# One attention kernel, three steps reordered at the end of each tile on VectorE and GpSimd

## The chip, the cores and the metric

The kernel runs on one core of a Trainium2 chip. The time is the device time of that core in microseconds (us), from launch to end. A core has five engines that run at once and meet through semaphores: TensorE (PE, with its weight loads as PEld), VectorE (DVE), ScalarE (ACT), GpSimd (POOL) and SyncE (SP, which here only issues DMAs). Each engine takes its instructions strictly in the order written.

## What is computed

Three layers follow each other on x (64 batches of 32 rows of 256): cross attention with 16 heads onto a context of 257 rows of 192 for each batch, local attention over a window of five rows, and a layer of eight experts of which each row uses one. Everything is float32.

```python
x = x + xattn(layernorm(x), ctx_768, mask, Wq, Wk, Wv, Wo)     # softmax over 257 keys, 16 heads of 16
x = x + local_attn(layernorm(x), Wq, bq, Wk, bk, Wv, bv)       # keys s-2 .. s+2 of the same batch
x = x + ffn(layernorm(x), Wr, br, W1, b1, W2, b2, W3, b3)      # expert = argmax(x @ Wr + br), gelu(gelu(x W1) W2) W3
```

## The kernel before

The first 410 us are the two attentions. The 2048 rows of x are 16 tiles T of 128 rows, and each tile holds four batches, k = 0 to 3. Every engine runs its own loop over T and k (`over_tiles`): T = -1, 0 and 1 written out, T = 2 to 13 in a hardware loop, T = 14 and 15 written out. The experts come after that and are not touched.

For each batch n = 4T + k, PE computes the scores (L1442), weighs the values of batch n - 1 (L1456), computes the keys of batch n + 1 (L1423), turns the first half of the probabilities (`transpose_probs(n, 0)`, L1470, into the bank ps_p), computes the values of batch n + 1 (L1431) and turns the second half (`transpose_probs(n, 1)`, again into ps_p). DVE adds the mask and finds the row minimum (L1040), finishes batch n - 1 (L1050 to L1057) and copies the first half out of ps_p (`copy_probT`, L1062). ACT takes the exponentials (L815), copies keys and values, and copies the second half out of ps_p (L827). POOL keeps a column of the probabilities (`keep_last_prob`, L657), splits the context of batch n + 2 into two parts (`split_ctx`, L644), places queries (L649) and shifts the context of batch n + 3 (L637).

The steps of whole tiles are threaded through this. In the slot k = 3 of tile T two chains meet, which the change touches:

- The rows for tile T + 2. DVE takes the moments of the x rows (`moments_of(0, T + 2, xt)`: L1024, then L1027 after a wait for L1024), POOL makes the reciprocal deviation (`scale_of(0, T + 2)`: L663, then L665), DVE normalises (`normalise(0, T + 2, ...)`, L1031, from xt to xn1, which raises xn1_done), and PE turns xn1 in slot k = 0 of tile T + 1 (`turn_next_rows`, L1515), right after that slot's scores and ahead of all its other work. SP waits for xn1_done too, before it loads the next x rows and, behind them, a context.
- The local attention of tile T - 1. PE computes its values (L1497), DVE adds their bias and scales the logits (`add_value_bias`, called from DVE's `middle`: L1079, L1080, which raises m_emptied), POOL shifts the band of allowed keys by a column of them (L694, band_shifted, which raises band_done), and DVE masks the local scores (`mask_local_scores`, called from DVE's `end`: L1072). ACT takes their exponentials in the next slot, ahead of that slot's own.

Three waits tie these to PE. `transpose_probs(n, 1)` overwrites ps_p and so waits for `copy_probT`:

```python
                    pe.wait_ge(p_copied[0], n + 1)     # L1466
```

`turn_next_rows` waits for the normalised rows:

```python
                pe.wait_ge(xn1_done, T + 2)            # L1513
```

And `keys` waits for `split_ctx` (split_done, L1419). What DVE and POOL do and in which order is written out by hand in their `iteration` functions. There the moments and the normalising exist in k = 3 for T = 0 to 13, and the local attention's steps for T = 1 to 15.

## Time and profile before

| | |
|---|---|
| median of 3 runs | 723.63 us (723.39 to 724.21) |
| the profiled execution | 723.63 us, of which its span, first to last instruction, is 721.9 us |
| PE busy | 695.3 us, 96% of the span |
| DVE busy | 469.1 us, 65% |
| ACT busy | 451.1 us, 62% |
| POOL busy | 425.4 us, 59% |
| mean granted clock of TensorE | 0.986 of full speed |

Busy time is the time in which an instruction was under way on the engine, and consecutive instructions overlap a little. A share says nothing about which wait ends last in a stage, which has to be read from the chain of work and from the timeline of that stage. The chain that ended last is 91% PE.

### The profile page before, as it was taken

What the parts mean: (1) busy time and instruction counts of PE and PEld (TensorE: products, weight loads), DVE (VectorE), ACT (ScalarE), POOL (GpSimd) and SP (SyncE); (2) the same over time, 40 slices, a digit from 0 to 9 for tenths busy, and PEclk for the clock granted to TensorE, in tenths of its full rate; (3) what the DMA queues carried; (4) which work ended last, traced back from release to release, by engine and by line L of the source; (5) the groups of instructions that cost most, each with busy time, mean ns of one, the idle gap of its engine ahead of it and who ended that gap; (6) DMA issues with size and microseconds to landing.
All of it is one profiled execution on the core that took longest, in us unless ns stands there. A gap on an engine that the chain in (4) does not pass through costs nothing.

```text
span 721.9 us, 26603 instructions
## 1 busy us (share of the span) xinstructions
PE 695.3 (96%) x9305; PEld 586.4 (81%) x9306; DVE 469.1 (65%) x1416; ACT 451.1 (62%) x1073; POOL 425.4 (59%) x578
## 2 busy tenths in 40 slices
PE   8999999999999999999999848999999999999996
PEld 7888888888888888888888737888888888888885
DVE  4466777777777766777777669999952990268000
ACT  4656666666666666666666344575756666575754
POOL 6476565656565656556665114677766676767553
PEclk9999999999999999999999978999999999999999
DMA  7433233322333343434322904239033531271000
GB/s 213 113 86 83 68 82 97 88 80 75 97 92 80 80 95 82 93 80 95 88 80 79 372 31 161 96 98 316 23 103 117 190 118 45 83 237 58 30 7 1
DMA packets 55985, 74.21 MB, mean 103 GB/s; under 512 B 6557, under 2 KB 41662, under 8 KB 55936
## 3 DMA queue, kind: packets, MB, share of 16 engines
q1 hardware_dynamic: 49792, 60.63, 29.7%
q0 software_dynamic: 2944, 8.13, 3.5%
q10 hardware_dynamic: 3200, 4.80, 1.8%
q8 instruction: 30, 0.49, 0.3%
q14 instruction: 19, 0.16, 0.1%
HBM read 67.17 MB, written 7.27 MB: 103 GB/s over the span
## 4 chain that ended last, share of the span: by engine, by line
PE 91%; DVE 3%; ACT 2%; issue 1%; POOL 1%; DMA 1%; SPq 0%; POOLq 0%; ACTq 0%; DVEq 0%
PE ps_s L1788 18%; PE ps_kv L1423 12%; PE ps_kv L1431 11%; PE ps_p L1470 8%; PE ps_o L1456 6%; PE ps_s L1442 6%; PE ps_o L1802 4%; PE ps_p L1736 4%; PE ps_kv L1736 4%; PE ps_s L1768 3%; PE ps_m L1579 2%; PE ps_m L1524 2%; PE ps_m L1583 2%; PE ps_m L1497 2%; PE ps_s L1796 1%
## 5 line engine op out<-in xcount | busy, mean ns | idle before, releaser
L1040 DVE CUSTOM_DVE_ANT_0 prob<-ps_s,mask_add 128x257 f32<-128x257 f32 x256 | 94.8, 422 | 73.9 <-PE ps_s L1442 73.9
L815 ACT ACTIVATE prob<-prob,neg_max 128x257 f32<-128x257 f32 x256 | 111.2, 500 | 43.9 <-DVE neg_max L1040 42.2
L1396 DVE TENSOR_TENSOR w<-w_raw,w 128x512 fp32r<-128x512 f32 x112 | 106.4, 953 | 3.7
L1393 DVE CAST w<-w_raw 128x512 fp32r<-128x512 f32 x94 | 66.2, 705 | 58.9 <-DMA w_raw<-in_L_ffn_W_dram 58.9
L644 POOL TENSOR_TENSOR ctx_parts<-ctx_raw,ctx_parts 128x512 fp32r<-128x512 f32 x64 | 82.8, 1294 | 24.7 <-ACT ctx_parts L810 22.9
L1788 PE MATMUL ps_s<-w,h_hi 128*128 x368 | 91.6, 400 | 1.2 <-ACT h_hi L946 0.8
L1431 PE MATMUL ps_kv<-wkv_hi,ctx_parts 128*128 128x256 f32 x512 | 84.6, 293 | 0.6 <-ACT kT L819 0.5
L1423 PE MATMUL ps_kv<-ctx_parts,wkv_hi 128*128 128x256 f32 x512 | 84.2, 292 | 0.2 <-POOL ctx_parts L644 0.2
L1788 PEld LDWEIGHTS ps_s<-w,h_hi 128*128 128x128 f32 x368 | 67.5, 187 | 18.9 <-issue 4.2
L657 POOL COPY last_prob<-prob 128x4 f32<-128x4 f32 x64 | 12.1, 189 | 119.0 <-ACT prob L815 112.6
L1470 PE MATMUL ps_p<-ident,prob 128*128 128x128 f32 x512 | 80.6, 276 | 1.2 <-DVE probT L1062 1.1
L823 ACT COPY v<-ps_kv 128x512 f32<-128x512 f32 x64 | 37.5, 587 | 70.4 <-PE ps_kv L1431 70.4
L752 POOL TENSOR_TENSOR h_lo<-h,h_hi 128x512 fp32r<-128x512 f32 x46 | 63.3, 1377 | 25.7 <-ACT h_hi L933 21.0
L1423 PEld LDWEIGHTS ps_kv<-ctx_parts,wkv_hi 128*128 128x128 f32 x512 | 69.2, 189 | 2.6 <-issue 0.4
L1431 PEld LDWEIGHTS ps_kv<-wkv_hi,ctx_parts 128*128 128x128 f32 x512 | 69.5, 190 | 2.1 <-ACT kT L819 1.3
L637 POOL TENSOR_TENSOR ctx_raw<-ctx_raw,last_ctxT 128x512 f32<-128x512 f32 x64 | 69.6, 1087 | 1.2 <-DMA ctx_raw<-in_ctx_turned_dram 1.2
L1470 PEld LDWEIGHTS ps_p<-ident,prob 128*128 128x128 f32 x512 | 60.3, 141 | 9.3 <-ACT prob L815 3.3
L920 ACT COPY lqk<-ps_s 128x512 f32<-128x512 f32 x23 | 13.5, 587 | 74.3 <-PE ps_s L1788 74.3
L1062 DVE COPY probT<-ps_p 128x512 f32<-128x512 f32 x64 | 43.9, 686 | 16.4 <-PE ps_p L1470 15.5
L929 ACT ACTIVATE h<-ps_s,bias_cols 128x128 f32<-128x128 f32 x176 | 50.2, 368 | 4.7 <-issue 3.8
L1456 PEld LDWEIGHTS ps_o<-v,probT 128*32 128x32 f32 x4096 | 41.4, 110 | 12.0 <-issue 12.0
L756 POOL TENSOR_TENSOR h_lo<-x3n,h_hi 128x512 fp32r<-128x512 f32 x22 | 30.5, 1385 | 32.0 <-ACT h_hi L969 32.0
(250 smaller groups left out, 1503.1 us busy)
## 6 DMA issues: line engine op xcount, KB each, us to landing
w_raw<-in_L_ffn_W_dram SPq DMA_DIRECT2D x24, 1024.0 KB, 7.3
ctx_raw<-in_ctx_turned_dram SPq DMA_DIRECT2D x63, 256.0 KB, 3.4
mask_add<-mask_dram SPq DMA_DIRECT2D x64, 128.5 KB, 3.3
rows_dram<-x3n ACTq DMA_DIRECT2D x16, 256.0 KB, 4.3
w_raw<-in_L_ffn_W_dram SPq DMA_DIRECT2D x8, 512.0 KB, 3.5
xt<-in_x_dram SPq DMA_DIRECT2D x16, 128.0 KB, 2.0
xr<-in_x_dram SPq DMA_DIRECT2D x16, 128.0 KB, 2.3
slot_x<-rows_dram,slot_ids POOLq DMA_INDIRECT x23, 4.0
```

Source lines behind the costliest of these rows:

```text
L637: g.tensor_tensor(ctx_raw[:, b, :, :], ctx_raw[:, b, :, :], last_ctxT[:, :, bass.ds(n, 1)].to_broadcast([P, 2, JM]), ALU.subtract).then_in ...
L644: g.tensor_tensor(ctx_parts[:, b % 2, 2:4, :], ctx_raw[:, b, :, :], ctx_parts[:, b % 2, 0:2, :].bitcast(F32), ALU.subtract).then_inc(split ...
L752: g.tensor_tensor(h1_parts[LO][:, fs, :], h1[:, fs, :], h1_parts[HI][:, fs, :].bitcast(F32), ALU.subtract).then_inc(h1_done, 1)
L815: a.activation(prob[:, g, :], prob[:, g, :], ACT.Exp, bias=neg_max[:, g:g + 1], scale=-1.0).then_inc(exp_done, 1)
L1040: d.tensor_tensor_reduce(prob[:, r, :], ps_s[r][:, 0:J], mask_add[:, k, :], -(HD ** -0.5), 3.0e38, ALU.add, ALU.min, neg_max[:, r:r + 1]). ...
L1393: d.tensor_copy(w[:, b, HI, part], raw[:, b, part]).then_inc(rounded, 1)
L1396: last = d.tensor_tensor(w[:, b, LO, part], raw[:, b, part], f32(w[:, b, HI, part]), ALU.subtract)
L1423: last = t.matmul(ps_kv[:, half * JM:(half + 1) * JM], w[:, 0, r, half * P:(half + 1) * P], ctx_parts[:, buffer, c, :], start=(i == 0), st ...
L1431: last = t.matmul(ps_kv[:, jt * D:(jt + 1) * D], ctx_parts[:, buffer, c, jt * P:(jt + 1) * P], w[:, 1, r, :], start=(i == 0), stop=(i == 4))
L1456: last = t.matmul(ps_o[h * S:(h + 1) * S, g * BLOCK:(g + 1) * BLOCK], probT[:, jt, g * P + h * S:g * P + (h + 1) * S], v[:, k % 2, jt, g / ...
L1470: last = t.transpose(ps_p[:, g * P:(g + 1) * P], prob[:, g, jt * P:(jt + 1) * P], ident[:, :])
L1788: last = t.matmul(ps_z2[:, :], h1_parts[hp][:, f, :], weight(w2, (2 * e + half) % RING, wp, f % 4 * F2, F2), start=(hp == HI and wp == HI ...
```

## The change

On DVE, in slot k = 3, `middle` (the value bias of the local attention) moves ahead of the moments of the next rows, and `end` (the local scores' masking) moves ahead of their normalising. On POOL, in the same slot, the shift of the band moves from behind `keep_last_prob` and `scale_of` to ahead of both. Nothing is added or taken away, and PE, ACT and SP keep their order.

```diff
@@ POOL, iteration
                 for k in range(BT):
                     n = BT * T + k
+                    if k == 3 and has_out:
+                        pool.wait_ge(m_emptied, turn(T, 6) + 1)
+                        alone(pool)
+                        g.tensor_scalar(band_shifted[:, :], band[:, :], lv[:, KEY_BIAS:KEY_BIAS + 1], None, ALU.add).then_inc(band_done, 1)
                     if in_tiles(T):
                         keep_last_prob(n, k)
                     if k == 3 and next_rows(T):
                         scale_of(0, T + 2)
-                    if k == 3 and has_out:
-                        pool.wait_ge(m_emptied, turn(T, 6) + 1)
-                        alone(pool)
-                        g.tensor_scalar(band_shifted[:, :], band[:, :], lv[:, KEY_BIAS:KEY_BIAS + 1], None, ALU.add).then_inc(band_done, 1)
@@ DVE, iteration
+                    if k % 2:
+                        middle(T, k)
                     if k == 3 and next_rows(T):
                         dve.wait_ge(x_in, 16 * (T + 3))
                         moments_of(0, T + 2, xt[:, :])
-                    if k % 2:
-                        middle(T, k)
                     if in_tiles(T):
                         copy_probT(n)
+                    end(T, k)
                     if k == 3 and next_rows(T):
                         normalise(0, T + 2, xt[:, :], xn1[:, :], xn1_done)
-                    end(T, k)
```

On DVE, in slot k = 3 of tile 1 (the loop over T = 2 to 13 has the same piece), stats and moments are the next rows' and xn is xn1:

```order
-L1024 BN_STATS stats<-xt 128x6
-L1027 BN_AGGR moments<-stats 128x2
 L1079 TENSOR_TENSOR lv<-ps_m,bv_rows 128x265
 L1080 TENSOR_SCALAR own_logits<-ps_m,spread 128x8
-L1062 COPY probT<-ps_p 128x512
-L1031 TENSOR_SCALAR xn<-xt,moments,rstd 128x256
+L1024 BN_STATS stats<-xt 128x6
+L1027 BN_AGGR moments<-stats 128x2
+L1062 COPY probT<-ps_p 128x512
 L1072 ISA lprob,lneg_max<-ps_m,band_shifted 128x128
 L1072 ISA lneg_max 128x1
+L1031 TENSOR_SCALAR xn<-xt,moments,rstd 128x256
```

The two instructions of the moments now stand between the value bias and the copy of probT, where they stood ahead of both, and the normalising has become the last instruction of the slot. The copy itself has the same neighbours otherwise.

On POOL, in the same slot of tile 1:

```order
-L657 COPY last_prob<-prob 128x4
-L663 TENSOR_SCALAR var_eps<-moments 128x1
-L665 TENSOR_TENSOR rstd<-var_eps,neg_half 128x1
-L694 TENSOR_SCALAR band_shifted<-band,lv 128x128
+L690 TENSOR_SCALAR band_shifted<-band,lv 128x128
+L657 COPY last_prob<-prob 128x4
+L663 TENSOR_SCALAR var_eps<-moments 128x1
+L665 TENSOR_TENSOR rstd<-var_eps,neg_half 128x1
 L644 TENSOR_TENSOR ctx_parts<-ctx_raw,ctx_parts 128x512
```

The shift of the band now stands first, the reciprocal deviation third and fourth, and the split of the context (L644) directly behind the reciprocal deviation.

## Rows read from the trace of the kernel before

**Rows 1.** The page's chain that ended last, shares by engine.
```profile
PE 91%; DVE 3%; ACT 2%; issue 1%; POOL 1%; DMA 1%; SPq 0%; POOLq 0%; ACTq 0%; DVEq 0%
```

**Rows 2.** Windows: stretch, its length, then each engine's busy us (instructions), clock, DMA.
```profile
196.00:220.50 24.50, 24.50 (x479) 20.80 (x478) 17.69 (x73) 16.39 (x37) 14.71 (x24) 1.00 0.31 86
```

**Rows 3.** Waits of PE and PEld, 50 to 420 us: total, times, longest.
```profile
PE ps_p L1470 <- DVE probT L1062: 1.1, 2, 0.8
...
PEld ps_p L1470 <- ACT prob L815: 3.3, 15, 0.3
```

**Rows 4.** Timeline of DVE, tile 8, slot k = 3 and after: start, duration, instruction, idle.
```profile
209.72 0.42 DVE L1024 BATCH_NORM_STATS2 stats<-xt 128x6 f32<-128x256 f32 x1
210.28 0.18 DVE L1027 BATCH_NORM_AGGREGATE moments<-stats 128x2 f32<-128x6 f32 x1
210.75 0.44 DVE L1079 TENSOR_TENSOR lv<-ps_m,bv_rows 128x265 f32<-128x265 f32 x1 [0.28 <-PE ps_m L1497]
211.10 0.22 DVE L1080 TENSOR_SCALAR own_logits<-ps_m,spread 128x8 f32<-128x8 f32 x1
211.23 0.68 DVE L1062 COPY probT<-ps_p 128x512 f32<-128x512 f32 x1
211.83 0.48 DVE L1031 TENSOR_SCALAR xn<-xt,moments,rstd 128x256 f32<-128x256 f32 x1
212.35 0.29 DVE L1072 CUSTOM_DVE_ANT_0 lprob<-ps_m,band_shifted 128x128 f32<-128x128 f32 x1
...
213.89 0.43 DVE L1040 CUSTOM_DVE_ANT_0 prob<-ps_s,mask_add 128x257 f32<-128x257 f32 x1 [1.24 <-PE ps_s L1442]
```

**Rows 5.** Timeline of PE, tile 8 slot k = 3 into tile 9.
```profile
212.05 0.29 PE L1431 MATMUL ps_kv<-wkv_lo,ctx_parts 128*128 128x256 f32 x1
212.17 0.60 PE L1470 MATMUL ps_p<-ident,prob 128*128 128x128 f32 x4
212.70 0.69 PE L1442 MATMUL ps_s<-kT,qd 32*64 32x257 f32 x16
213.32 0.44 PE L1515 MATMUL ps_m<-ident,xn 128*128 128x128 f32 x2
...
215.64 0.81 PE L1470 MATMUL ps_p<-ident,prob 128*128 128x128 f32 x4
```

**Rows 6.** Timeline of POOL, tile 8, slot k = 3.
```profile
210.16 0.19 POOL L657 COPY last_prob<-prob 128x4 f32<-128x4 f32 x1 [2.29 <-ACT prob L815]
210.66 0.22 POOL L663 TENSOR_SCALAR var_eps<-moments 128x1 f32<-128x1 f32 x1 [0.32 <-DVE moments L1027]
210.97 0.57 POOL L665 TENSOR_TENSOR rstd<-var_eps,neg_half 128x1 f32<-128x1 f32 x1
211.53 0.64 POOL L694 TENSOR_SCALAR band_shifted<-band,lv 128x128 f32<-128x128 f32 x1
212.13 1.31 POOL L644 TENSOR_TENSOR ctx_parts<-ctx_raw,ctx_parts 128x512 fp32r<-128x512 f32 x1
213.40 0.39 POOL L649 TENSOR_TENSOR qd<-q,head_mask 128x128 f32<-128x128 f32 x1
```

**Rows 7.** Timelines of tile 1, slot k = 1: DVE's copy.
```profile
52.16 0.68 DVE L1062 COPY probT<-ps_p 128x512 f32<-128x512 f32 x1
```

**Rows 8.** The same slot on PE, which waited for that copy.
```profile
52.29 0.28 PE L1431 MATMUL ps_kv<-wkv_lo,ctx_parts 128*128 128x256 f32 x1
52.89 0.66 PE L1470 MATMUL ps_p<-ident,prob 128*128 128x128 f32 x4 [0.32 <-DVE probT L1062]
```

**Rows 9.** Timeline of POOL, tile 0, slot k = 0: deviation, then split.
```profile
12.82 0.57 POOL L665 TENSOR_TENSOR rstd<-var_eps,neg_half 128x1 f32<-128x1 f32 x1
13.36 1.27 POOL L644 TENSOR_TENSOR ctx_parts<-ctx_raw,ctx_parts 128x512 fp32r<-128x512 f32 x1
```

**Rows 10.** The same slot on DVE: the normalising that needs that deviation.
```profile
13.61 1.18 DVE L1031 TENSOR_SCALAR xn<-xt,moments,rstd 128x256 f32<-128x256 f32 x1
```

**Rows 11.** Line L1031, 100 to 420 us: count, least, median and longest ns.
```profile
L1031 DVE TENSOR_SCALAR xn<-xt,moments,rstd x11: 477/482/491, 113.8 to 358.9; 128x256 f32<-128x256 f32 x11
```

## The prediction

> **What bounds the kernel now.** I read the chain that ended last first: it is 91% PE [rows 1]. Then the windows, for one tile of the attention loop: PE is busy for 24.50 of 24.50 us at the full granted clock, while DVE, ACT and POOL have 7 to 10 us to spare [rows 2]. So in this stage a tile lasts as long as PE's own queue, and the other engines cost nothing until PE waits for one. The table of waits says where that is near: between 50 and 420 us the turning of probabilities waited for DVE's copy of probT only twice, 1.1 us in all, and PE's weight loads waited for ACT's exponentials 15 times, 3.3 us in all [rows 3]. The first is a wait that DVE normally just avoids. The second is slack of another kind: PE reaches the turning a little early once per tile, so a delay ahead of it is partly hidden there. Last I read the timelines of the three engines around the slot k = 3 of tile 8 [rows 4 to 6], since the change acts in that slot alone. All clock times below are of that tile.
>
> **How often.** Moments and normalising are moved against the local attention's steps only where both exist, in tiles 1 to 13: 13 times. In tiles 14 and 15 only POOL's order changes.
>
> **Part A: the moments go behind the value bias.** Before, DVE took the moments at 209.72 to 210.46 and then still stood idle for 0.28 us until PE's local values were there, at 210.75 [rows 4]. The moments were free: they filled a wait. After, DVE waits through that time (the values come from PE, whose order is the same), does the value bias at 210.75 and 211.10, and only then the moments, in front of the copy of probT. The copy started at 211.23. The pair costs its first start to its second, 0.56 us, plus the second's own slot, between 0.10 (if it overlaps its successor by 0.08 to 0.09, as L1080 and L1062 overlap) and 0.18 (its duration) [rows 4]: 0.66 to 0.74, and I take 0.68. The copy then starts at 211.91 and ends, 0.68 later, at 212.59.
>
> PE wants ps_p back at 212.17 for the second turning [rows 5]. One earlier case shows what a late copy does: it ended at 52.16 + 0.68 = 52.84 [rows 7] and PE began at 52.89, 0.05 later, with 0.66 us for the four turnings instead of 0.60, because the weights could not be loaded ahead [rows 5, 8]. So PE begins at 212.64 or 212.65, 0.48 late, and loses 0.06 more: 0.54 us per tile. The cover that hid the copy until now was 212.17 - (211.91 + 0.05) = 0.21 us; the pair is three times as long. Nothing on PE's queue gives this back: the following scores, at 212.70, come 0.54 later, and every engine that answers them moves along. 13 x 0.54 = 7.0 us. Bounds: without the reload and with the short slot 0.46 - 0.06 = 0.40 (5.2 us), with the long one 0.60 (7.8 us).
>
> **Part B: the deviation and the normalising come later.** POOL sees a semaphore of DVE about 0.20 us after the instruction's end (210.28 + 0.18 = 210.46, then L663 at 210.66) [rows 4, 6]. The value bias ends at 211.32, so the band's shift starts at 211.52, almost where it started before (211.53), and takes 0.60 until the next can start. Then keep_last_prob, from 212.13, whose slot I put at 0.2 to 0.3 from its duration of 0.19; then L663 near 212.4, L665 0.31 later, and 0.56 after that the split of the context, near 213.28 (the spacings are those of rows 6). The moments, finished by 211.97, are no longer what L663 waits for. The deviation itself ends near 213.29, where it used to end at 211.54.
>
> DVE has by then finished the local masking (about 212.51 to 212.88) and waits. It sees the deviation 0.2 us after its end, near 213.5, but POOL has already begun the split, which takes 1.31 us, to 214.59 [rows 6]. What does the normalising cost beside it? Two kinds of rows answer. In tiles where POOL's shorter shift of the band runs beside it, 0.48 us (11 times, 477 to 491 ns) [rows 11]. And in tile 0 exactly the coming sequence stands in the trace: the deviation ended at 13.39, the split began at 13.36, the normalising began at 13.61 and took 1.18 us, to 14.79, which is 0.16 after the split's end at 14.63 [rows 9, 10]. Tile 8 has the same 0.14 behind the band's shift (212.17, then 212.31) [rows 4, 6], so the 0.48 is itself an operation that waited for POOL. I take the wait to POOL's end plus 0.16: the normalising ends near 214.75 and PE can turn the rows at 214.80.
>
> The Trainium skill, page "SBUF — State Buffer", section "Who interferes with whom", gives the same reading a rule: VectorE in a mode that uses both ports, which a float32 tensor_scalar from SBUF to SBUF can enter, and GpSimd share one port pair, and whoever starts first holds it for the whole instruction while the other stands still. By that rule part B costs as worked out here; by the 0.48 us of the later rows taken as a plain duration it would cost nothing, and the sum would be 730.6 us.
>
> PE wants to turn the rows at 213.32 [rows 5], and with part A's 0.54 at 213.86. So it waits 214.80 - 213.86 = 0.94 us. Of this, 0.21 comes back in the same slot: the turning at 215.64 lasted 0.81 instead of 0.60 because it waited for exponentials that follow from the scores [rows 5], and the scores stand ahead of the new wait. The mask of these scores is itself pushed by the late normalising, to about 214.67 from 213.89 + 0.54 = 214.43, but the exponentials still come before PE, which is now 0.94 later. Net 0.73 us per tile, 13 x 0.73 = 9.5 us. Bounds: nothing if the normalising runs at 0.48 (it ends at 213.98, PE waits 0.17 and gets it back in the 0.21), and 0.94 each, 12.2 us, if nothing is given back.
>
> **What costs nothing, and under which cover.** keep_last_prob ends near 212.32 instead of 210.35; DVE needs it for the next mask at 213.89 or later. The split ends at 214.59 instead of 213.44; its keys come on PE a good microsecond after the turned rows, so after 214.80 they don't wait, and if part B's wait did not exist the cover would still be some 0.3 us. SP sees xn1_done 2.4 us later and loads x rows and one context that much later; both are wanted only in slots k = 1 and k = 3 of the next tile. The masking of local scores moves from 212.35 to about 212.51, and ACT's exponentials of it stand behind its own copy out of ps_p, which follows PE's second turning: neither gain nor loss. In tiles 14 and 15 the band's shift waits for the value bias as before, and keep_last_prob falls behind it, with over a microsecond before DVE asks.
>
> **The sum.** 723.63 us is the profiled execution's own time, 1.73 above its span, and also the median of the runs. 723.63 + 7.0 + 9.5 = 740.1 us.
>
> **Rivals.**
> - The normalising is not held up by the split (for instance it gets in between two POOL instructions): only part A, 723.63 + 7.0 = 730.6 us. For it speak the 11 rows at 0.48 us, against it the 1.18 us of tile 0, whose sequence is the coming one. 11%.
> - The normalising loses to the next POOL instruction as well. The placing of queries (0.39) starts before the split has ended, 0.04 us earlier in rows 6; if DVE had to wait for its end too, each tile would lose some 0.35 more, 4.6 us: 744.7 us. Against it stands tile 0, where DVE came in at the end of the split. 5%.
> - Not slower: the copy of probT has room for the moments. This decides at 0.21 us: if the pair's 0.56 us between its two starts is mostly a wait that shrinks in the new place, so that the pair takes no more than that, part A is gone, the deviation is early too, and with part B hidden in the 0.21 of the exponentials the time is 723.6 us. Against it: the second instruction reads what the first one writes, and the first alone lasts 0.42 [rows 4]. 4%, of which 1 point for a gain, since nothing that PE waits for comes earlier in the tile.
>
> **How the numbers follow.** The forecast with both parts has 80%, and its own range is 5.2 + 6.5 = 11.7 to 7.8 + 12.2 = 20.0 us more, 735.3 to 743.6 (6.5 for a part B of 0.5 per tile, if POOL gets to the deviation 0.2 us sooner than I think). To leave out no more than 2 in 10 the range reaches down to the first rival and a little up: 730 to 745 us. A measurement of this kernel tells about 0.2% (1.4 us) from no change; by that bound faster has 1%, the same 3%, slower 96%.
>
> **What would show it.** In the changed kernel PE's second turning of slot k = 3 waits for DVE's copy of probT in 13 tiles, by about 0.4 us of idle time; the turning of rows (L1515) waits for DVE's normalising in 13 tiles, by about 0.9; the normalising lasts about 1.2 us and begins 0.2 behind the split; the turning after it (215.64 in the old trace) is back at 0.60 us. A tile lasts 25.8 instead of 24.5 us. It would be wrong if the granted clock in the loop fell below 1.00, if the copy of probT got ahead, or if the normalising stayed at half a microsecond.

## The result, and the profile of the changed kernel

| | before | after |
|---|---|---|
| median | 723.92 us (723.39 to 724.35, 6 runs) | 736.71 us (736.43 to 737.02, 6 runs) |
| ratio | | 1.0183, 95% interval 1.0173 to 1.0194 |
| profiled execution | 723.63 us, span 721.9 | 736.44 us, span 734.7 |
| tile 8 of the loop, 215.61 to 241.14 in after | 24.52 us | 25.53 us |
| mean of the tiles T = 2 to 12 | 24.51 us | 25.55 us |

The changed kernel is 12.8 us slower. The forecast was 740.1 us, 16.5 slower, and the range held the result. The page of the changed kernel, its busy times and the shares of the chain that ended last:

```profile
PE 695.1 (95%) x9305; PEld 584.9 (80%) x9306; DVE 479.8 (65%) x1416; ACT 454.0 (62%) x1073; POOL 425.7 (58%) x578
...
PE 83%; DVE 7%; POOL 3%; issue 3%; ACT 2%; DMA 1%; POOLq 0%; ACTq 0%; SPq 0%; DVEq 0%
```

PE's work is the same (695.1 us, 695.3 before), and DVE is busy 10.7 us longer with the same instructions. PE's share of the chain fell from 91% [rows 1] to 83%, and DVE and POOL took it over: PE now waits in the loop. The windows show it, stretch, length and then PE, PEld, DVE, ACT, POOL busy, clock and DMA, for the tile that answers to [rows 2]:

```profile
215.61:241.14 25.53, 24.63 (x481) 20.81 (x479) 18.72 (x73) 16.66 (x37) 14.64 (x24) 1.00 0.31 82
```

0.90 us of a tile are idle on PE, where there was none, still at the full granted clock. The waits of PE between 50 and 430 us name two releasers, in us, times and longest:

```profile
PE ps_m L1515 <- DVE xn L1031: 7.4, 13, 0.7
...
PE ps_p L1470 <- DVE probT L1062: 5.4, 15, 0.8
```

The second row includes the two waits of [rows 3] (1.1 us in all); the other 13 make 4.3 us, 0.33 each. The normalising's line, whole kernel (count, least, median and longest ns):

```profile
L1031 DVE TENSOR_SCALAR xn<-xt,moments,rstd x16: 412/1348/1353, 4.8 to 372.4; 128x256 f32<-128x256 f32 x16
```

Against 0.48 us in the loop before [rows 11] the same instruction now lasts 1.35. The timeline of tile 8 (as the prediction counts, the eighth from T = 0, so T = 7; the same tile in every experiment below), slot k = 3, shows both chains. Its clock is 5.99 us ahead of that of [rows 4 to 6]. Each row has start, duration, instruction and, in brackets, the idle time before it:

```profile
216.74 0.44 DVE L1079 TENSOR_TENSOR lv<-ps_m,bv_rows 128x265 f32<-128x265 f32 x1 [0.94 <-PE ps_m L1497]
...
217.22 0.42 DVE L1024 BATCH_NORM_STATS2 stats<-xt 128x6 f32<-128x256 f32 x1
...
217.52 0.64 POOL L690 TENSOR_SCALAR band_shifted<-band,lv 128x128 f32<-128x128 f32 x1 [3.65 <-DVE own_logits L1080]
...
217.90 0.69 DVE L1062 COPY probT<-ps_p 128x512 f32<-128x512 f32 x1
...
218.10 0.19 POOL L657 COPY last_prob<-prob 128x4 f32<-128x4 f32 x1
218.25 0.22 POOL L663 TENSOR_SCALAR var_eps<-moments 128x1 f32<-128x1 f32 x1
...
218.55 0.57 POOL L665 TENSOR_TENSOR rstd<-var_eps,neg_half 128x1 f32<-128x1 f32 x1
...
218.65 0.66 PE L1470 MATMUL ps_p<-ident,prob 128*128 128x128 f32 x4 [0.33 <-DVE probT L1062]
...
219.09 1.27 POOL L644 TENSOR_TENSOR ctx_parts<-ctx_raw,ctx_parts 128x512 fp32r<-128x512 f32 x1
219.16 1.35 DVE L1031 TENSOR_SCALAR xn<-xt,moments,rstd 128x256 f32<-128x256 f32 x1 [0.36 <-POOL rstd L665]
...
219.32 0.69 PE L1442 MATMUL ps_s<-kT,qd 32*64 32x257 f32 x16
...
220.56 0.44 PE L1515 MATMUL ps_m<-ident,xn 128*128 128x128 f32 x2 [0.55 <-DVE xn L1031]
...
222.89 0.60 PE L1470 MATMUL ps_p<-ident,prob 128*128 128x128 f32 x4
```

The copy of probT now stands between the moments and the masking, where it stood between the value bias and the normalising. Read the rows from the back. PE turns the rows at 220.56, 0.05 after the normalising's end at 220.51. That end is 0.15 behind the split's (219.09 + 1.27 = 220.36), which is the tile 0 case of [rows 9, 10] again. The split stands directly behind the deviation, and the deviation stands behind the band's shift and with it behind the value bias, which needs PE's values (L1497). Put on the old clock, PE turns the rows at 214.57 instead of 213.32: 1.25 us late. The last row is the turning that waited for exponentials in [rows 5]; it is back at 0.60 us, which returns 0.21. A tile costs 1.25 - 0.21 = 1.04 us more, and the starts of L1497 in tiles 1 and 14 are 332.11 us apart, against 318.68 before: 13.43 us for 13 tiles.

The other 0.6 us came back behind the loop. There, TensorE's granted clock fell once in the profiled execution of the kernel before and not in that of the one after. The 4 us that start with the same work, in before, then in after, by windows:

```profile
408.00:412.00 4.00, 4.00 (x71) 3.84 (x59) 1.70 (x7) 0.04 (x1) 0.00 (x0) 0.57 1.04 392
```

```profile
421.40:425.40 4.00, 3.58 (x83) 3.13 (x84) 1.96 (x8) 0.29 (x2) 0.00 (x0) 1.00 1.05 394
```

Both come behind some 1.5 us of idle PE. The control below, whose attentions are those of the kernel before, kept the clock at 1.00 in the same place (408 to 414 us), so this fall does not come from the attention code. Why the same idle time brought the clock to half speed (2.4 to 1.2 GHz) in one of them and not in the others was not tried. The stretch from L1497 of tile T = 14 to the end took 340.9 us in before and 340.3 in after, and 338.3 to 343.7 in the kernels below, so totals are less sharp than tiles.

### The profile page after: what moved, and what is told of

Its sections match the earlier page's. It is cut to its first block, busy times and chain, and to the rows that moved or that the text cites. A ratio compares the mean times of both kernels' runs of the same rounds, so it can differ in the third digit from the quotient of the medians.

```text
span 734.7 us, 26603 instructions
## 1 busy us (share of the span) xinstructions
PE 695.1 (95%) x9305; PEld 584.9 (80%) x9306; DVE 479.8 (65%) x1416; ACT 454.0 (62%) x1073; POOL 425.7 (58%) x578
## 4 chain that ended last, share of the span: by engine, by line
PE 83%; DVE 7%; POOL 3%; issue 3%; ACT 2%; DMA 1%; POOLq 0%; ACTq 0%; SPq 0%; DVEq 0%
PE ps_s L1788 18%; PE ps_kv L1423 12%; PE ps_kv L1431 8%; PE ps_p L1470 6%; PE ps_o L1456 6%; PE ps_s L1442 4%; PE ps_o L1802 4%; PE ps_p L1736 4%; PE ps_kv L1736 4%; PE ps_s L1768 3%; DVE xn L1031 2%; PE ps_m L1579 2%; PE ps_m L1524 2%; PE ps_m L1497 2%; PE ps_m L1583 2%
## 5 line engine op out<-in xcount | busy, mean ns | idle before, releaser
L644 POOL TENSOR_TENSOR ctx_parts<-ctx_raw,ctx_parts 128x512 fp32r<-128x512 f32 x64 | 82.4, 1287 | 31.1 <-ACT ctx_parts L810 29.3
L1470 PE MATMUL ps_p<-ident,prob 128*128 128x128 f32 x512 | 78.4, 275 | 5.4 <-DVE probT L1062 5.4
```

What stands on the lines that cost most here:

```text
L644: g.tensor_tensor(ctx_parts[:, b % 2, 2:4, :], ctx_raw[:, b, :, :], ctx_parts[:, b % 2, 0:2, :].bitcast(F32), ALU.subtract).then_inc(split ...
L1470: last = t.transpose(ps_p[:, g * P:(g + 1) * P], prob[:, g, jt * P:(jt + 1) * P], ident[:, :])
```

## The experiments

All changed kernels below read the expert's number for PE (in the experts' stage, behind the attentions) through a bounded load. The control has only that. They are compared with the kernel before on the same chip; "tile" is the mean distance from one start of L1497 to the next, for T = 2 to 12, where the clock stayed at 1.00: 24.51 us in before.

**The control.**

```diff
-pe.reg_load(expert_in[q], slot_expert_int[0:1, bass.ds(i, 1)])
+pe.reg_mov(expert_in[q], pe.value_load(slot_expert_int[0:1, bass.ds(i, 1)], min_val=0, max_val=E - 1))
```

> A base for the others. It is the kernel before, with one difference in the experts' stage, which all experiments share: PE's load of a slot's expert number goes through a bounded load and a register move instead of a plain load, two or three more PE instructions in each of 23 slots that issue no work. Every theory expects the attention loop as in the kernel before (24.5 us a tile), and a total of 723.9 us, at most 2 us more if those instructions stand on PE's path.

723.6 us against 723.43 (ratio 1.0002, 0.9992 to 1.0012), tile 24.54. The other load costs nothing, and the differences below belong to their own edits.

**Part A undone.** The changed kernel with the moments back ahead of the value bias, so that the copy of probT is on time.

```diff
+                    if k == 3 and next_rows(T):
+                        dve.wait_ge(x_in, 16 * (T + 3))
+                        moments_of(0, T + 2, xt[:, :])
                     if k % 2:
                         middle(T, k)
-                    if k == 3 and next_rows(T):
-                        dve.wait_ge(x_in, 16 * (T + 3))
-                        moments_of(0, T + 2, xt[:, :])
```

> The changed kernel with DVE's moments back ahead of the value bias, so that the copy of probT is on time; the late masking order (end ahead of the normalising) and POOL's new order stay. Theory 1 (the two waits overlap): the normalising ends when POOL's split ends, at a moment that hangs on the value bias and POOL's order alone, so PE gets the rows at the same moment; it no longer waits for the copy (0.63 us a tile), but waits 1.25 instead of 0.62 for the rows, and gets 0.21 back at the exponentials: 13 x 1.04 = 13.5 more than the base, as the changed kernel (736.7). Theory 2 (the two waits add, as the prediction summed them): the 0.63 goes away, 13 x 0.42 = 5.5 more, 729.4.

737.09 us (ratio 1.0189, 1.0172 to 1.0206), tile 25.56: as slow as the full change. The waits of PE, 50 to 430 us, and PE's turning of rows in tile 8:

```profile
PE ps_m L1515 <- DVE xn L1031: 15.3, 13, 1.3
...
PE ps_p L1470 <- DVE probT L1062: 1.1, 2, 0.8
```

```profile
220.58 0.44 PE L1515 MATMUL ps_m<-ident,xn 128*128 128x128 f32 x2 [1.18 <-DVE xn L1031]
```

The 13 late copies are gone, and their time has gone into the wait for the normalising, 1.18 us instead of 0.55. The two waits are not two costs: the second ends at a moment that doesn't depend on the first.

**POOL's order alone, and DVE's order alone**, each put into the kernel before. The edits are POOL's half and DVE's half of the change.

```diff
@@ POOL, iteration: POOL's order alone
+                    if k == 3 and has_out:
+                        pool.wait_ge(m_emptied, turn(T, 6) + 1)
...
                     if in_tiles(T):
                         keep_last_prob(n, k)
                     if k == 3 and next_rows(T):
                         scale_of(0, T + 2)
-                    if k == 3 and has_out:
-                        pool.wait_ge(m_emptied, turn(T, 6) + 1)
...
@@ DVE, iteration: DVE's order alone
+                    if k % 2:
+                        middle(T, k)
                     if k == 3 and next_rows(T):
                         dve.wait_ge(x_in, 16 * (T + 3))
                         moments_of(0, T + 2, xt[:, :])
-                    if k % 2:
-                        middle(T, k)
                     if in_tiles(T):
                         copy_probT(n)
+                    end(T, k)
                     if k == 3 and next_rows(T):
                         normalise(0, T + 2, xt[:, :], xn1[:, :], xn1_done)
-                    end(T, k)
```

> The kernel before with POOL's change alone: the band's shift first, DVE in its old order, so the normalising stands ahead of the local masking. Theory 1: the deviation is as late as in the changed kernel, the normalising starts 0.07 behind the split and ends with it, and the local masking queues behind it; PE's turning of rows needs both, since the masking empties ps_m: wait 1.5 a tile, less 0.21: 13 x 1.32 = 17.2 more than the base, 741.1, slower than the changed kernel although only a part of it is there. Theory 2 (a part costs at most what the whole costs): 5 to 10 more, 729 to 734.

> The kernel before with DVE's change alone, POOL in its old order (keep, deviation, band's shift, split). Theory 1 (every wait follows from who is queued behind whom; PE gets the rows when the last of the chain is done): the moments end at the value bias plus 0.9, so the deviation ends near 213.04 on tile 8's clock of the kernel before, the band's shift near 213.65, the local masking after it, and the normalising starts inside the split and ends with it, near 215.05, against 213.32 when PE wants the rows: 1.78 - 0.21 = 1.57 a tile, 13 x 1.57 = 20.4 more, 744. So each half of the change alone would cost more than both together. Theory 2 (parts add up to the whole, and POOL's part costs some 19): nothing is left for DVE's part, 724 to 726.

743.35 us (741.12 to 746.31; ratio 1.0264, 1.0243 to 1.0284), tile 25.82; and 749.37 us (747.71 to 754.16; ratio 1.0377, 1.0337 to 1.0417), tile 26.10. Each half alone costs more than both together. With POOL's half alone, DVE still has its old order, normalising ahead of masking. Its timeline of tile 8:

```profile
222.52 1.34 DVE L1031 TENSOR_SCALAR xn<-xt,moments,rstd 128x256 f32<-128x256 f32 x1 [1.26 <-POOL rstd L665]
...
223.78 0.28 DVE L1072 CUSTOM_DVE_ANT_0 lprob<-ps_m,band_shifted 128x128 f32<-128x128 f32 x1
...
224.20 0.43 PE L1515 MATMUL ps_m<-ident,xn 128*128 128x128 f32 x2 [1.46 <-DVE lneg_max L1072]
```

So PE's turning of rows has a second condition: it writes ps_m, and the masking must have read the local scores there. With DVE's half alone, DVE's masking waits for a band that POOL shifts only behind the deviation, and the normalising stands behind that masking:

```profile
224.22 1.27 POOL L644 TENSOR_TENSOR ctx_parts<-ctx_raw,ctx_parts 128x512 fp32r<-128x512 f32 x1
224.44 0.29 DVE L1072 CUSTOM_DVE_ANT_0 lprob<-ps_m,band_shifted 128x128 f32<-128x128 f32 x1 [1.26 <-POOL band_shifted L694]
224.66 0.97 DVE L1031 TENSOR_SCALAR xn<-xt,moments,rstd 128x256 f32<-128x256 f32 x1
...
225.69 0.62 PE L1515 MATMUL ps_m<-ident,xn 128*128 128x128 f32 x2 [1.08 <-DVE xn L1031]
```

The expected steps per tile (1.32 and 1.57) were met at 1.31 and 1.58. The totals ran over by 2 to 5 us. In each of the two traces the granted clock fell behind the wait in 3 of the 13 tiles, which last 27.4 to 27.5 us, 1.4 to 1.6 more.

**Only the value bias ahead of the moments**, in the kernel before; the normalising stays ahead of the masking, and POOL is untouched.

```diff
+                    if k % 2:
+                        middle(T, k)
                     if k == 3 and next_rows(T):
                         dve.wait_ge(x_in, 16 * (T + 3))
                         moments_of(0, T + 2, xt[:, :])
-                    if k % 2:
-                        middle(T, k)
```

> The kernel before with the value bias ahead of the moments, and nothing else: part A of the prediction by itself. The copy of probT is late by 0.63 us a tile (0.49 of wait, 0.06 for weights not loaded ahead, 0.08 before the scores). The normalising starts during the band's shift, gets in behind it and ends near 213.80, before PE wants it at 213.95. Theory: 13 x 0.63 = 8.2 more, 731.7. Rival (the deviation, now behind the late moments, is too late as well): up to 13 x 1.5 = 19.5 more, 743.

735.56 us (ratio 1.0168, 1.0151 to 1.0185), tile 25.46, that is 0.95 more a tile and not 0.63. The expectation's forecast counted the late copy alone. Its rival, a deviation that comes too late as well, is what shows, by way of the band. Tile 8:

```profile
218.46 0.66 POOL L694 TENSOR_SCALAR band_shifted<-band,lv 128x128 f32<-128x128 f32 x1
218.50 0.47 DVE L1031 TENSOR_SCALAR xn<-xt,moments,rstd 128x256 f32<-128x256 f32 x1 [0.48 <-POOL rstd L665]
...
219.09 1.26 POOL L644 TENSOR_TENSOR ctx_parts<-ctx_raw,ctx_parts 128x512 fp32r<-128x512 f32 x1
219.31 0.29 DVE L1072 CUSTOM_DVE_ANT_0 lprob<-ps_m,band_shifted 128x128 f32<-128x128 f32 x1 [0.33 <-POOL band_shifted L694]
...
219.74 0.43 PE L1515 MATMUL ps_m<-ident,xn 128*128 128x128 f32 x2 [0.24 <-DVE lneg_max L1072]
```

The late moments make the deviation and with it the band late, and the second condition of L1515 (ps_m read out) bites again. The normalising tells something else: it began 0.04 behind the band's shift and ended at 218.97, 0.15 ahead of that instruction's end. So here, in all 13 tiles, the band's shift does not hold it. In the kernel before it does: there the normalising begins 0.29 to 0.31 behind the band's shift and ends 0.14 to 0.15 after it in all 13 tiles, shorter where it began later, as in [rows 4, 6]. The same instruction took 0.41 us at 4.83 us of that trace, where nothing ran on POOL.

**A small instruction between the deviation and the split**, in the changed kernel, to give DVE time to get in.

```diff
+                    if k == 3 and next_rows(T):
+                        g.tensor_copy(spacer[:, :], neg_half[:, :])    # 128x1
                     if in_tiles(T) and exists(T, k + 2):
                         split_ctx(*later(T, k, 2))
```

> The changed kernel with one tiny POOL instruction (a copy of 128x1 into a scratch column, of no use to the result) between the deviation and the split in slot k = 3. Theory 1 (the normalising loses to the split by a start that is 0.07 us too late, and stands still until the split ends): it now comes in ahead of the split, lasts about 0.4 us instead of 1.35, is done at about the time PE wants it, and only the late copy is left: 13 x 0.63 = 8.2 more than the base, 732.1. Rival (the normalising is slow or late for another reason than who starts first): no change against the changed kernel, or 13 x 0.2 = 2.6 more, 736.7 to 739.3.

735.78 us (ratio 1.0169, 1.0152 to 1.0186), tile 25.67. A miss of 3.7 us. The tile is 0.12 longer than in the changed kernel; the total is lower all the same because this kernel's stretch behind the loop is the shortest of all, 338.3 us. Tile 8:

```profile
219.93 0.19 POOL L699 COPY spacer<-neg_half 128x1 f32<-128x1 f32 x1
220.02 1.48 DVE L1034 TENSOR_SCALAR xn<-xt,moments,rstd 128x256 f32<-128x256 f32 x1 [0.35 <-POOL rstd L666]
220.07 1.27 POOL L645 TENSOR_TENSOR ctx_parts<-ctx_raw,ctx_parts 128x512 fp32r<-128x512 f32 x1
```

The normalising now began 0.05 ahead of the split, and still ended 0.16 behind it. So the order of the starts in the trace is not what decides at such a distance.

**More room: the placing of queries between the deviation and the split.** Once in the changed kernel, once together with part A undone.

```diff
                     if k == 3 and next_rows(T):
                         scale_of(0, T + 2)
+                    if has_q and k == 3:
+                        if in_tiles(T):
+                            pool.wait_ge(s_filled, BT * T + k + 1)
+                        place_queries(k)
                     if in_tiles(T) and exists(T, k + 2):
                         split_ctx(*later(T, k, 2))
...
-                    if has_q and k >= 1:
+                    if has_q and k in (1, 2):
```

> The changed kernel with one POOL step swapped in slot k = 3: the placing of queries (0.39 us) ahead of the split instead of behind it. The spacer of 0.19 us in the run before was too short: the normalising started 0.05 ahead of the split and still ended with it. Where it started 0.35 ahead of the end of another POOL instruction (the band's shift in the kernel before) it came in right behind that. Theory 1 (DVE has to be under way some 0.2 us before POOL's next instruction starts): with 0.39 us of cover the normalising ends near 213.65 on tile 8's clock, PE does not wait for it, and only the late copy is left: 13 x 0.63 = 8.2 more, 731.8. Theory 2 (once late the normalising loses to the split whatever lies between): 736 to 737 or, with a wait longer by 0.36, 741.

> The changed kernel with both remedies: DVE's moments back ahead of the value bias, and POOL's placing of queries ahead of the split. The masking ahead of the normalising and the early shift of the band stay. Theory 1: the copy is on time, the normalising ends near 213.65 where PE wants the rows at 213.32, so 0.38 of wait less 0.21 that comes back, plus up to 0.1 for the later split: 13 x 0.17 to 0.3 = 2.2 to 3.9 more, 725.8 to 727.5. If the additive sum were right, this would be the kernel before: 723.6.

731.59 us (ratio 1.0111, 1.0095 to 1.0128), tile 25.17; and 727.5 us (ratio 1.0048, 1.0031 to 1.0065), tile 24.77. The first of them, tile 8:

```profile
217.01 0.40 POOL L649 TENSOR_TENSOR qd<-q,head_mask 128x128 f32<-128x128 f32 x1
217.08 0.48 DVE L1035 TENSOR_SCALAR xn<-xt,moments,rstd 128x256 f32<-128x256 f32 x1 [0.36 <-POOL rstd L665]
...
217.37 1.32 POOL L644 TENSOR_TENSOR ctx_parts<-ctx_raw,ctx_parts 128x512 fp32r<-128x512 f32 x1
217.88 0.44 PE L1519 MATMUL ps_m<-ident,xn 128*128 128x128 f32 x2
```

Begun 0.29 ahead of the split, the normalising takes 0.48 us and PE's products wait for it nowhere. It does not look free of POOL here either: in every tile of the loop it began 0.07 behind the placing of queries and ended 0.15 behind that one's end (217.41), as it does with the split in the changed kernel, and 0.48 is more than the 0.41 without POOL. It stands behind an instruction of 0.40 us instead of one of 1.27. What is left is part A by itself: 0.65 a tile, close to the 0.63 by which tile 8's scores are late in the changed kernel (213.33 instead of 212.70 on the old clock). With part A undone as well, 0.25 a tile is left, so undoing it gives back 0.40 here. PE waits 4.1 us in 13 times for the normalising, which the late deviation delays, and then for the split, which now comes later. Tile 8 of this second kernel:

```profile
214.56 1.33 POOL L644 TENSOR_TENSOR ctx_parts<-ctx_raw,ctx_parts 128x512 fp32r<-128x512 f32 x1
...
215.17 0.74 PE L1460 MATMUL ps_o<-v,probT 128*32 128x17 f32 x64
...
215.94 0.74 PE L1427 MATMUL ps_kv<-ctx_parts,wkv_hi 128*128 128x256 f32 x4
```

The keys (L1427) start 0.05 after the split's end (215.89), and 0.77 after the start of L1460 instead of 0.70, in all 13 tiles.

**The split as two instructions of half the width**, at k = 3 of the changed kernel.

```diff
+                if b == 1 and halved:
+                    g.tensor_tensor(ctx_parts[:, b % 2, 2:3, :], ctx_raw[:, b, 0:1, :],
+                                    ctx_parts[:, b % 2, 0:1, :].bitcast(F32), ALU.subtract)
+                    g.tensor_tensor(ctx_parts[:, b % 2, 3:4, :], ctx_raw[:, b, 1:2, :],
+                                    ctx_parts[:, b % 2, 1:2, :].bitcast(F32), ALU.subtract).then_inc(split_done, 1)
+                    return
```

> The changed kernel with POOL's split of slot k = 3 written as two instructions of 256 columns instead of one of 512, in unchanged order. Theory 1 (the normalising stands still for the one POOL instruction that got there first, and comes in between two): it starts 0.07 behind the first half as before, and ends with the first half plus 0.15, so lasts 0.7 to 0.8 us instead of 1.35; PE gets the rows before it wants them, a tile takes 25.16 us as with the queries first, 731.6. Theory 2 (it stands still as long as POOL is busy at all, or the two share the memory by proportion): 1.35 us or more, a tile of 25.5, 736.7.

732.68 us (ratio 1.0121, 1.0104 to 1.0138), tile 25.16:

```profile
216.95 0.73 POOL L645 TENSOR_TENSOR ctx_parts<-ctx_raw,ctx_parts 128x256 fp32r<-128x256 f32 x1
217.02 0.81 DVE L1037 TENSOR_SCALAR xn<-xt,moments,rstd 128x256 f32<-128x256 f32 x1 [0.36 <-POOL rstd L671]
...
217.64 0.78 POOL L647 TENSOR_TENSOR ctx_parts<-ctx_raw,ctx_parts 128x256 fp32r<-128x256 f32 x1
217.88 0.44 PE L1521 MATMUL ps_m<-ident,xn 128*128 128x128 f32 x2
```

DVE was held 0.15 beyond the end of the first half (217.68) and not by the second. What it stands behind is one instruction of POOL, not the work, and the wait is as long as that instruction.

**The copy of probT ahead of the moments**, in the changed kernel: a repair of part A at the cost of part B.

```diff
                     if k % 2:
                         middle(T, k)
+                    if in_tiles(T):
+                        copy_probT(n)
                     if k == 3 and next_rows(T):
                         dve.wait_ge(x_in, 16 * (T + 3))
                         moments_of(0, T + 2, xt[:, :])
-                    if in_tiles(T):
-                        copy_probT(n)
```

> The changed kernel with the copy of probT ahead of the moments (value bias, copy, moments, masking, normalising). The copy is on time again. But the moments end 0.60 later, now later than POOL asks for them, so the deviation ends near 213.64 on tile 8's clock of the kernel before, the split starts at once and ends at 214.88, and the normalising ends near 215.03: wait 1.76, back 0.21, 1.55 a tile: a period of 26.07 us, 723.6 + 20.2 = 743.8. If TensorE's clock falls in some tiles as it did in the two runs with waits of 1.1 to 1.5 us (at 1.37 us for each such tile, 3 tiles each), up to 748. Rival (the late copy is what costs, as part A of the prediction): 729.4.

761.66 us (ratio 1.0532, 1.0501 to 1.0564), far over the expected 743.8 to 748. PE in tile 8, and the windows around it (with the clock third from the end):

```profile
233.95 0.44 PE L1515 MATMUL ps_m<-ident,xn 128*128 128x128 f32 x2 [1.67 <-DVE xn L1031]
234.32 0.99 PE L1456 MATMUL ps_o<-v,probT 128*32 128x17 f32 x64
235.24 1.22 PE L1423 MATMUL ps_kv<-ctx_parts,wkv_hi 128*128 128x256 f32 x4
```

```profile
234.00:236.00 2.00, 2.00 (x69) 1.79 (x70) 1.97 (x12) 1.71 (x4) 1.16 (x2) 0.62 0.30 75
236.00:238.00 2.00, 2.00 (x12) 2.00 (x11) 0.32 (x2) 0.22 (x1) 0.19 (x1) 0.53 0.81 213
```

Behind an idle 1.67 us the granted clock is near half, and PE's next instructions take 0.99 and 1.22 us where they take 0.74 and 0.71 at the full clock. The tile lasts 27.5 us, and 10 of the 13 tiles are like it; the other 3 last 26.0 to 26.2, near the 26.07 that was expected. Tile 0, which has no local attention and was left alone by the original change, is also hit here: L1515 waits 1.9 us there, the granted clock between 40 and 50 us is 0.83, and the loop starts 3.7 us later.

**The same, with PE kept busy** by 12 unneeded turnings of the identity into an unused part of ps_m, ahead of the wait for the rows, from T = 2 on.

```diff
+                if not (isinstance(T, int) and T < 2):
+                    for _ in range(12):
+                        t.transpose(ps_m[:, 2 * P:3 * P], ident[:, :], ident[:, :])
                 pe.wait_ge(xn1_done, T + 2)
```

> The kernel of the run with the copy first (761.7 us), whose tiles last 27.5 us where the waits alone account for 26.07, and in whose trace the granted clock falls to half for about 2 us right behind PE's wait of 1.67 us for the normalised rows. The one difference: from tile 2 on, PE turns an identity matrix 12 times (0.11 us each, into unused columns of ps_m) ahead of that wait, so that 1.3 of the 1.67 us are filled with work of no use to the result. Theory 1 (the extra 1.4 us a tile is the clock, which falls because PE stands still that long): the clock stays at 1.00, a tile lasts 26.1 us, 723.6 + 20.2 = 743.8. Theory 2 (the extra time is another wait): no change, 761, or 12 x 0.1 more.

749.29 us (ratio 1.0351, 1.0333 to 1.0369). Of the 5.5 us above the expectation 3.7 are tile 0's, which it had left out; the rest lies behind the loop (343.7 us in its trace). PE in tile 8, and that tile's window:

```profile
226.04 1.53 PE L1515 MATMUL ps_m<-ident 128*128 128x128 f32 x12
227.79 0.44 PE L1518 MATMUL ps_m<-ident,xn 128*128 128x128 f32 x2 [0.22 <-DVE xn L1031]
```

```profile
222.34:248.41 26.07, 25.85 (x492) 22.09 (x491) 18.67 (x73) 16.53 (x37) 14.65 (x24) 1.00 0.33 81
```

The rows come no sooner, but the clock stays at 1.00 and a tile lasts 26.07. So of the 3 us a tile of the experiment before, 1.55 was the wait and 1.4 the clock that fell behind it.

**A try at less than before**: PE's queries (L1524) ahead of the turning of probabilities in k = 0, in the kernel before, so that PE has work while the exponentials are still missing (the 0.81 in [rows 5]).

```diff
+                    if k == 0 and has_q:
+                        queries(T)
                     if in_tiles(T):
                         transpose_probs(n, 0)
-                    if k == 0 and has_q:
-                        queries(T)
```

> A try at a faster kernel, from the kernel before: in slot k = 0 PE computes the queries (1.07 us for 8 products) ahead of the first turning of the probabilities instead of behind it, so that its 0.21 us of waiting for exponentials is covered. The queries then wait about 0.1 for DVE's copy of the turned rows, and DVE's copy of probT and all behind it comes 0.8 later, with the output rows of slot k = 1 just behind. Gain of 0.1 to 0.2 in 12 tiles if DVE's later steps stay hidden: 721.5 to 722.5; a loss of up to 0.3 a tile, 727, if PE then waits for attnT.

728.57 us (ratio 1.0071, 1.0054 to 1.0088), tile 24.81: slower by the 0.3 a tile of the expectation's bad case, and by 0.7 us more ahead of tile 1. PE's new wait between 50 and 430 us:

```profile
PE ps_m L1579 <- DVE attnT L1160: 3.6, 13, 0.4
```

The turning comes later, and with it DVE's queue and the attention output that PE wants later. None of the variants was faster than the kernel before.

**One rule for all of them.** PE's L1497 starts both chains and L1515 ends them, so the distance of their starts in tile 8 is the measure. Before it is 213.32 - 209.62 = 3.70 us. What exceeds this is the delay, and 0.21 of it comes back at the exponentials if PE waited at L1515, behind the scores. If PE didn't wait there, the delay is ahead of the scores, and nothing comes back. The last column is the tile less 24.51, from unrounded means.

| | distance | delay | gives for a tile | measured |
|---|---|---|---|---|
| the full change | 4.95 | 1.25 | 1.04 | 1.04 |
| part A undone | 4.94 | 1.24 | 1.03 | 1.04 |
| POOL's order alone | 5.23 | 1.53 | 1.32 | 1.31 |
| DVE's order alone | 5.49 | 1.79 | 1.58 | 1.58 |
| spacer | 5.07 | 1.37 | 1.16 | 1.16 |
| copy first, kept busy | 5.45 | 1.75 | 1.54 | 1.55 |
| value bias first alone | 4.70 | 1.00 | 0.79 | 0.95 |
| queries first | 4.35 | 0.65 | 0.65 | 0.65 |
| split halved | 4.41 | 0.71 | 0.71 | 0.65 |
| queries first, part A undone | 4.08 | 0.38 | 0.17 | 0.25 |

Three stand out. With the value bias first alone (0.79 for 0.95) less comes back: PE's weight loads still wait for exponentials 9 times, 1.6 us in all, where the full change has no such wait left and the kernel before had 15 [rows 3]. With the split halved (0.71 for 0.65) 0.65 of the delay is ahead of the scores, as with the queries first, and the 0.06 on top, which lies behind them, can come back. In the last row (0.17 for 0.25) the keys' wait for the late split, 0.07, comes on top.

## Why the prediction was right, and where it was not

- **What bounds the loop, and how often**: right. PE had no idle time, the waits that the change brought lengthened the tile but for the 0.21 that came back, and there are 13 of each.
- **Part A, the late copy**: its mechanism was right, its term in the sum was not. The copy started at 217.90 (211.91 on the old clock, as predicted), PE's second turning was late by 0.49 (0.48 predicted) and lasted 0.66. The scores were late by 0.63 instead of 0.54; the rest is mostly the gap ahead of their weight load, 0.25 us instead of 0.17, for which the trace names no releaser. But the 7.0 us booked for it are not its own. The undoing of part A gave 737.09 us, so in this kernel it costs nothing: it lies inside part B's wait, which ends 0.05 after the normalising however late PE gets there. The prediction had the two in the right relation when it took part B's wait from the due time already moved by 0.54, so its sum of 1.27 a tile was the end of the chain all the same (214.80 - 213.32 - 0.21); what failed is that it presented them as two prices. By that sum, a reader would have repaired the copy and hoped for 7 us. Only where the normalising stands behind a short instruction (queries first) does the copy cost by itself, 0.65 a tile, of which undoing it gave back 0.40.
- **Part B, the order of events**: right in every releaser. The normalising was held by the split, as in tile 0, and the second turning in k = 0 came back from 0.81 to 0.60.
- **Part B, its size**: this term made most of the 3.4 us by which the time was forecast too high. PE was predicted to turn the rows at 214.80 and did so at 214.57. The split started at 213.10 instead of 213.28, since keep_last_prob took a slot of 0.15 us (218.10 to 218.25) where I put 0.2 to 0.3, and L665 came 0.30 and the split 0.54 after it (0.31 and 0.56 assumed). The split lasted 1.27, not 1.31. Together that is 0.23 a tile, 3.0 us. PE's own wait was 0.55 and not 0.94, since it also came to the rows later than the 213.86 of the sum; that did not move the time at which they were ready. Another 0.6 us came back behind the loop, which no term of the prediction held, and the median before was 0.3 above the 723.63 that the sum started from.
- **The deviation's latency**: I let DVE see the deviation 0.2 us after its end and start the normalising 0.2 behind the split. It started 0.04 after the deviation's end (219.16 against 219.12), only 0.07 behind the split's start. The 0.2 came from tile 0 [rows 9, 10], where DVE was still masking until the normalising began and so tells nothing of a latency. This did not change the end, which follows the split's, but it put the outcome much closer to the first rival than the prediction knew.
- **The reading of the 0.48 us** as "itself an operation that waited for POOL": borne out in the kernel before, where the normalising ended 0.14 to 0.15 after the band's shift in all 13 tiles, and with the queries first, where it ended 0.14 to 0.16 after the queries. With the value bias first alone it began only 0.04 behind the band's shift, took 0.47 and ended before it. Why the band's shift did not hold it there is open.
- **The rivals.** "Only part A" (730.6) did not come about, but giving the normalising room made it: 731.59. "Loses to the next POOL op too" did not happen: the normalising ended at 220.51, inside the placing of queries (220.31, 0.45 us). "Not slower" fell with the first wait.
- **What costs nothing**: right for keep_last_prob, for the split's keys and for SP. The masking was called neither gain nor loss. In the full change it is, but POOL's half alone and the value bias alone showed that it is a condition of L1515, through ps_m. The prediction followed three waits of PE into this chain, and this fourth one was missing.

The Trainium skill's rule, page "SBUF — State Buffer", section "Who interferes with whom", is that whoever issues first gets the shared pair for the whole instruction while the other fully blocks. The split in two agrees (the wait shrank with the instruction), and so do the band's shift in the kernel before and the queries placed first. Two runs do not agree if the starts in the trace are taken for the claim: with the value bias first alone the normalising started 0.04 us behind the band's shift and was not held, and with the spacer it started 0.05 ahead of the split and lost. Starts that close don't show who issued first.

## What to carry to other kernels

When an edit moves several steps of one chain, price the moment at which the chain's last step releases the bottleneck engine, once, from the instruction that starts the chain, and don't add up the waits on the way: undoing the first of two waits here gave back nothing. Before a scalar-sized result is handed to VectorE, look at what GpSimd runs directly behind it: a long instruction there can triple the time of the one that needed the result (0.48 to 1.35 us here), and with a useful piece of GpSimd work of 0.4 us between them it stood behind that short piece instead. And a bottleneck engine's wait can have a second price: behind waits of 1.07 to 1.67 us the clock fell in some tiles, at 1.4 to 1.6 us each.

## What was not expected of the hardware

- **TensorE's clock behind single waits.** With waits of 0.33 and 0.55 us a tile, and of 1.18, the granted clock stayed at 1.00 in the loop. With 1.46 us (POOL's order alone) and with 1.07 (DVE's alone, 0.33 of idle shortly before it) it fell to half in 3 of 13 tiles, and with 1.67 in 10 of 13, for some 2 to 4 us, at 1.4 to 1.6 us of time each. Twelve turnings of the identity in the gap kept it at 1.00. Why the 1.07 brought it and the 1.18 did not was not tried.
- **A held instruction ends with the one that held it.** In eight kernels the normalising ended 0.14 to 0.16 us after the split (or its first half), whether it began 0.07 behind it, 0.44 behind it or 0.05 ahead of it. It did the same after the band's shift (0.64 us) in the kernel before and after the placing of queries (0.40). In the loop the one exception is the band's shift with the value bias first alone.
- **How early is early enough.** 0.05 us ahead of the split was not, 0.29 was. Where between them it turns was not tried.
- **Latencies are not one number.** POOL's deviation reached DVE in 0.04 us, its band 0.18 to 0.19 after the shift's end, and DVE's result reached POOL in 0.20 to 0.21.
